# Second layer of a two-layer block: the transform back split into two 64-row blocks in two PSUM banks, and the input projection moved to one bank with four pixel buffers

## The chip, the core and the metric

The kernel runs on one core of a Trainium2 chip. The metric is the device time of one execution in microseconds (us). Engines are named as in the profile: PE is TensorE, PEld its weight loads, DVE is VectorE, ACT ScalarE, POOL GpSimd, SP SyncE. SBUF is the on-chip working memory; PSUM, in eight banks, is where products land.

## What is computed

Two layers act on an image batch x of shape (2, 384, 128, 128), each as x + layer(groupnorm(x)). The first layer is attention over channels; the change does not touch it. The second, cut to what matters:

```python
P = 8
t = jnp.einsum('bchw,oc->bohw', x, w_in)              # input projection, 384 -> 384
tp = t.reshape(b, hid, h // P, P, w // P, P)
tf = jnp.fft.rfft2(tp, axes=(3, 5))                   # 8x8 patches
tf = tf * fft_filter[None, :, None, :, None, :]
t = jnp.fft.irfft2(tf, s=(P, P), axes=(3, 5)).reshape(b, hid, h, w)
t = conv_general_dilated(t, w_dw, ..., feature_group_count=hid)   # 3x3, by channel
x1, x2 = (t[:, :hid // 2], t[:, hid // 2:])
g = jax.nn.gelu(x1, approximate=False) * x2
return jnp.einsum('bchw,oc->bohw', g, w_out)          # output projection, 192 -> 384
```

## The kernel before

Everything is float32; products that must be fast are split into a high and a low part in a format that PE takes in one pass (three matmuls for one), and the others are plain float32 matmuls, of which the trace shows two passes each (a load and a matmul for each pass).

The second layer works on chunks of eight image rows: 16 chunks for each of two images, and one more short step for each image's last row. The loop `over_slots` runs each engine's `slot(b, k, odd)` once per chunk, and each `slot` goes through eight positions j = 0 to 7. The order of the work on every engine is what stands in `slot`; tables give what else falls on which position (`OUT_AT`, `TAPS_AT`, `PRODUCT_AT` and so on). There are 2 x 16 x 8 = 256 blocks. A block is 8 rows by 16 pixels of all 384 channels, so two 8x8 patches, 128 pixels.

For block j PE and ACT do this:

- `project` (L1526 on, PE): nine matmuls, block j's 128 pixels against the 384 outputs, into bank j % 2 (`s1_ps`). Pixels are then on partitions. It waits until the copy of block j - 2 has emptied the bank.
- `keep_pixels` (L1603 on, ACT): copies that bank to `pixels[:, j % 2]`. It waits until `transform` of block j - 2 has read that buffer.
- `transform` (L1537 on, PE, at position j + 2): the 128x128 matrix `forward` takes the pixels to 128 coefficients, 384 columns wide, into bank 2.
- `filter_block` (DVE): multiplies bank 2 by the filter into `spectra[:, j % 2]`.
- `transform_back` (L1543 on, PE, at position j + 4): for each of three channel groups t the loaded operand is `spectra` (128 coefficients by 128 channels) and the streamed one is `inverse` (128 coefficients by 128 pixels); the three products go side by side into bank 3 (`inv_ps`). Channels are on partitions again. It waits for `filtered` of its block and for `u_written` of the block before.
- `write_window` (L1609 on, ACT, same position): copies bank 3 into the window `u`, from which the 3x3 convolution reads.

`inverse` holds both patches of the block: its rows 0 to 63 are the coefficients of the first patch and rows 64 to 127 those of the second, and the columns are ordered row, patch, pixel in the row. Where row and column are of different patches it holds zeros.

So at position j PE runs `project(j)`, `transform_back(j - 4)`, `transform(j - 2)`, and at positions 5, 7 and 1 also `project_out`: for each of its two output halves a matmul with 128 rows (L1560) and then one with 64 rows (L1564), where one half of the image rows uses partitions 0 to 63 and bank 6 and the other partitions 64 to 127 and bank 7. ACT runs `keep_pixels(j)`, `write_window(j - 4)`, and then centre taps, products, GELU, normalisation and the high parts of the next chunk's input, as the tables say. DVE carries 16 of the convolution's tap steps a chunk (L1767), the gate (L1775 to L1785), the filter (L1756) and the residual sums (L1801). POOL adds the taps of the third channel group and makes the low parts.

Of the kernel before, what the change touches and what calls it, by code (L numbers as in the profile page):

```python
# [35 lines left out]
P = 128  # L36
B = 2
CH = 384
T = CH // P
# [5 lines left out]
R = 8  # L45
CW = R * W
HALF = CW // 2
UR, UW = R + 2, W + 2
# [3 lines left out]
BLK = P // R  # L52
# [10 lines left out]
def after(engine, semaphore, value):  # L63

    if not isinstance(value, int) or value > 0:
        engine.wait_ge(semaphore, value)
# [116 lines left out]
def two_layers(nc, x, wqkv, wdw0, wproj, temperature, a1, a2, a3, a4, filt, win, wdw1, wout,  # L183
# [11 lines left out]
    with ExitStack() as whole:  # L195
# [3 lines left out]
        banks = whole.enter_context(nc.psum_tensor("banks", [P, 8, 512], F32))  # L199
# [36 lines left out]
        with ExitStack() as ctx:  # L236
            def sb(name, shape, dtype=F32):
                return ctx.enter_context(nc.sbuf_tensor(name, shape, dtype))

            def sem(name):  # L240
                return ctx.enter_context(nc.semaphore(name))
# [154 lines left out]
        with ExitStack() as ctx:  # L396
# [45 lines left out]
            u = sb("u", [P, QT, UR, UW])  # L442
# [503 lines left out]
        def late(name, shape, dtype=F32):  # L946
            return whole.enter_context(nc.sbuf_tensor(name, shape, dtype))
# [10 lines left out]
        forward, inverse = late("forward", [P, P]), late("inverse", [P, P])  # L958
# [390 lines left out]
        with ExitStack() as ctx:  # L1349
# [33 lines left out]
            x_high, x_low = high, low  # L1383

            xr = xs[:, 0:2]
            pixels = sb("pixels", [P, 2, CH])
            spectra = sb("spectra", [P, 2, CH])
            u = sb("f_u", [P, 2, T, UR, UW])
            y = xs[:, 2:4, 0:2, :]
            product = sb("f_product", [P, PRODUCTS, CW])  # L1390
            aside = xs[REST:2 * REST, 2, 2, :]
            s1_ps = [banks[:, i, 0:CH] for i in (0, 1)]
            coef_ps, inv_ps = banks[:, 2, 0:CH], banks[:, 3, 0:CH]
            acc = banks[:, 4:6, :].rearrange("p a n -> p (a n)")
            out_ps = [banks[:, i, :] for i in (6, 7)]

# [5 lines left out]
            pixels_kept = sem("f_pixels")  # L1402
            coef_ready = sem("f_coef")
# [38 lines left out]
            def transformed(b, k, j=0):  # L1442

                if not isinstance(k, int):
                    return True
                return b < B and (k < C if j >= 0 else 1 <= k <= C)
# [6 lines left out]
            def tail(c):  # L1453
                return isinstance(c, int) and c == C
# [67 lines left out]
            @block.tensor  # L1522
            def _(pe):
                pe.wait_ge(f_cleared, CLEARED)

                def project(b, k, odd, j):  # L1526
                    q = (b * C + k) * NBLK + j
                    if j == 0:
                        pe.wait_ge(xn_ready, (b * C + k + 1) * T)
                    after(pe, pixels_kept, q - 1)  # L1530
                    for t in range(T):
                        for i, (xp, w) in enumerate(((x_high, wi_high), (x_low, wi_high), (x_high, wi_low))):
                            last = nc.tensor.matmul(s1_ps[j % 2], xp[:, odd, t, j * P:(j + 1) * P], w[:, t, :],  # L1533
                                                    start=(t == 0 and i == 0), stop=(t == T - 1 and i == 2))
                    last.then_inc(s1_ready, 1)

                def transform(b, k, j):  # L1537
                    p = (b * C + k) * NBLK + j
                    pe.wait_ge(pixels_kept, p + 1)
                    after(pe, filtered, p)  # L1540
                    nc.tensor.matmul(coef_ps, forward[:], pixels[:, j % 2, :], start=True, stop=True).then_inc(coef_ready, 1)

                def transform_back(b, k, j):  # L1543
                    p = (b * C + k) * NBLK + j
                    pe.wait_ge(filtered, p + 1)
                    after(pe, u_written, p)
                    for t in range(T):
                        last = nc.tensor.matmul(inv_ps[:, t * P:(t + 1) * P], spectra[:, j % 2, t * P:(t + 1) * P],
                                                inverse[:], start=True, stop=True)
                    last.then_inc(inv_ready, 1)  # L1550

                def project_out(b, c, s, m):
                    g = b * NC + c
                    n = W if tail(c) else HALF
                    of = slice(m * P, (m + 1) * P)
                    if m == 0:
                        pe.wait_ge(gated, g + 1)
                    after(pe, summed, g * OUTS + 2 * m)
                    for h in range(1 if tail(c) else 2):
                        nc.tensor.matmul(out_ps[h][:, 0:n], wo[:, 0, of], y[:, s, 0, h * HALF:h * HALF + n], start=True, stop=False)  # L1560

                    for h in range(1 if tail(c) else 2):
                        own = slice(h * REST, (h + 1) * REST)
                        last = nc.tensor.matmul(out_ps[h][:, 0:n], wo[own, 1, of], y[own, s, 1, h * HALF:h * HALF + n],  # L1564
                                                start=False, stop=True)
                    last.then_inc(out_ready, 1)

                def slot(b, k, odd):
                    for j in range(NBLK):
                        if transformed(b, k):  # L1570
                            project(b, k, odd, j)
                        if opening(b, k) and j in (1, 3):
                            tensor[j // 2](pe)
                        if transformed(b, k, j - INV_LAG):
                            transform_back(b, k, j - INV_LAG)
                        if transformed(b, k, j - COEF_LAG):
                            transform(b, k, j - COEF_LAG)
                        if j in OUT_AT:
                            m, back = OUT_AT[j]
                            if chunk_at(b, k, back):  # L1580
                                project_out(*chunk_at(b, k, back), place(b, odd, back), m)
                over_slots(pe, slot)

            @block.scalar
            def _(act):
# [17 lines left out]
                def keep_pixels(b, k, j):  # L1603
                    q = (b * C + k) * NBLK + j
                    act.wait_ge(s1_ready, q + 1)
                    after(act, coef_ready, q - 1)
                    nc.scalar.copy(pixels[:, j % 2, :], s1_ps[j % 2]).then_inc(pixels_kept, 1)

                def write_window(b, k, s, j):  # L1609
                    p = (b * C + k) * NBLK + j  # L1610
                    g = b * NC + k
                    if j == 0:

                        after(act, tapped, (g - 1) * 2 * CHAIN)
                        after(act, window_ready, g)
                    act.wait_ge(inv_ready, p + 1)
                    at = 1 + j % NBLK * BLK
                    nc.scalar.copy(u[:, s, :, 2:UR, at:at + BLK], inv_ps.rearrange("p (t r w) -> p t r w", t=T, r=R)
                                   ).then_inc(u_written, 1)

                def wait_window(b, c):
# [246 lines left out]
```

## Time and profile before

| what | value |
|---|---|
| time, median of 3 runs | 3663.83 us (3662.97 to 3666.37) |
| the profiled execution, its own time | 3666.29 us |
| its span in the trace | 3664.5 us |
| PE busy over the span | 91% |
| DVE busy over the span | 89% |
| POOL busy over the span | 79% |
| ACT busy over the span | 76% |

The time is that of the device, the span runs from the first to the last instruction of the profiled execution. Busy time of PE counts a matmul from its start until its results are written, so neighbours in the pipeline overlap: a float32 matmul of 128 columns is listed with 275 ns and the next one starts 110 ns later. The pace of PE is therefore read from starts. A matmul that had to wait for its weights is listed from the moment it stood first in line, with the load's time in it. The rate of PE's clock that the throttle granted is listed with each stretch (1.00 is 2.4 GHz).

### The profile page before, as it was taken

The page shows a single profiled execution, that of the slowest core. Times are in us where ns is not written, and L with a number is a line of the kernel's source. Part 1 is how long each engine was busy: PE and PEld are TensorE (multiplying, and loading weights), DVE is VectorE, ACT ScalarE, POOL GpSimd, SP SyncE. Part 2 cuts the span into 40 slices and gives each one's busy share as a digit, 9 for nine tenths or more (in the row PEclk, how much of TensorE's full clock was granted, in tenths as well). Part 3 has the DMA queues.
Part 4 walks back from the last instruction along what each step waited for, and adds up shares of the span by engine and source line. Part 5 has one row for each costly group of instructions (what it writes and reads, how often), then busy time and mean ns, then how long its engine had stood idle before and what let it go on. Part 6 is the DMA issues. An engine that isn't in the chain of part 4 may idle for free. (4 is left out here: it accounts for less than half of the span.)

```text
span 3664.5 us, 55093 instructions
## 1 busy us (share of the span) xinstructions
PE 3337.1 (91%) x19304; PEld 2635.3 (72%) x19304; DVE 3265.4 (89%) x3386; ACT 2786.2 (76%) x3801; POOL 2885.1 (79%) x1288
## 2 busy tenths in 40 slices
PE   0499999999999999999999679999999998999996
PEld 0487777777787777777777558888777775777773
DVE  6769999999999999999999866665799998899998
ACT  0179999999999999999999722223888886788884
POOL 1159999999999999999999745554788886788884
PEclk9999999999999999999999789999999999999998
DMA  9712222121224222122221279998133343333332
GB/s 365 297 39 80 73 82 81 68 77 68 80 70 109 74 85 77 68 77 74 79 76 57 76 266 382 385 380 305 73 148 128 137 155 123 136 153 125 138 134 108
DMA packets 207762, 504.48 MB, mean 138 GB/s; under 512 B 13413, under 2 KB 96437, under 8 KB 207157
## 3 DMA queue, kind: packets, MB, share of 16 engines
q1 hardware_dynamic: 183572, 439.23, 32.8%
q10 hardware_dynamic: 16768, 58.83, 4.0%
q0 software_dynamic: 7200, 3.54, 0.5%
q8 instruction: 131, 2.15, 0.2%
q14 instruction: 91, 0.74, 0.1%
HBM read 310.45 MB, written 155.71 MB: 127 GB/s over the span
## 5 line engine op out<-in xcount | busy, mean ns | idle before, releaser
L907 DVE SCALAR_TENSOR_TENSOR banks<-u,taps,banks 128x1024 f32<-128x1024 f32 x1344 | 1638.9, 1283 | 49.6 <-ACT banks L731 43.7
L858 POOL TENSOR_TENSOR pool_y<-pool_y,product 128x1024 f32<-128x1024 f32 x512 | 1228.4, 2402 | 117.6 <-ACT product L731 75.1
L1713 POOL TENSOR_TENSOR p_x<-p_x,f_product 128x1024 f32<-128x1024 f32 (+1 forms) x272 | 616.4, 2266 | 187.7 <-ACT f_product L1627 137.4
L731 ACT ACTIVATE product<-u,taps 128x1024 f32<-128x1024 f32 x640 | 727.4, 1159 | 6.4 <-POOL pool_y L858 5.2
L609 PE MATMUL banks<-x_high,wq_high 128*128 128x512 f32 x1728 | 725.8, 420 | 0.1
L609 PE MATMUL banks<-x_high,wq_low 128*128 128x512 f32 x1728 | 686.2, 397 | 0.0
L609 PE MATMUL banks<-x_low,wq_high 128*128 128x512 f32 x1728 | 685.2, 397 | 0.0
L1767 DVE SCALAR_TENSOR_TENSOR banks<-f_u,taps,banks 128x1024 f32<-128x1024 f32 (+1 forms) x510 | 627.3, 1230 | 14.1 <-ACT banks L1627 4.1
L720 ACT ACTIVATE u<-banks,bias 128x512 f32<-128x512 f32 x576 | 399.9, 694 | 88.8 <-PE banks L609 86.4
L609 PEld LDWEIGHTS banks<-x_low,wq_high 128*128 128x128 f32 x1728 | 327.0, 189 | 79.7
L1241 POOL TENSOR_TENSOR low<-loaded,high 128x1024 fp32r<-128x1024 f32 x96 | 228.7, 2413 | 189.8 <-ACT high L1181 189.8
L609 PEld LDWEIGHTS banks<-x_high,wq_high 128*128 128x128 f32 x1728 | 327.3, 189 | 62.1 <-ACT u L720 1.4
L609 PEld LDWEIGHTS banks<-x_high,wq_low 128*128 128x128 f32 x1728 | 328.1, 190 | 60.7
L1533 PE MATMUL banks<-wi_high,high 128*128 128x384 f32 x768 | 318.4, 415 | 8.8 <-POOL low L1701 4.5
L1181 ACT CAST high<-loaded 128x1024 fp32r<-128x1024 f32 x96 | 94.4, 1047 | 284.3 <-DVE p_x L1334 217.5
L858 POOL TENSOR_TENSOR lead_y<-lead_y,product 128x1024 f32<-128x1024 f32 x128 | 307.3, 2401 | 0.0
L625 PE MATMUL banks<-u,lead_diag 128*128 128x256 f32 x1280 | 299.9, 380 | 0.0
L1627 ACT ACTIVATE f_product<-f_u,taps 128x1024 f32<-128x1024 f32 (+1 forms) x272 | 288.6, 1105 | 0.0
L625 PEld LDWEIGHTS banks<-u,lead_diag 128*128 128x128 f32 x1280 | 239.4, 189 | 44.4 <-ACT lead_y L783 7.8
L636 PE MATMUL banks<-identity,y 128*128 128x128 f32 x1536 | 243.4, 282 | 20.7 <-ACT qkT L775 13.8
L1533 PE MATMUL banks<-wi_high,low 128*128 128x384 f32 x768 | 261.1, 340 | 0.0
L1533 PE MATMUL banks<-wi_low,high 128*128 128x384 f32 x768 | 261.0, 340 | 0.0
(209 smaller groups left out, 6368.9 us busy)
## 6 DMA issues: line engine op xcount, KB each, us to landing
st_x<-in_x SPq DMA_DIRECT2D x32, 1536.0 KB, 11.4
loaded<-v_scratch SPq DMA_DIRECT2D x32, 1536.0 KB, 11.1
p_x<-in_x SPq DMA_DIRECT2D x32, 1536.0 KB, 14.0
x_scratch<-p_x ACTq DMA_DIRECT2D x32, 1536.0 KB, 13.0
loaded<-x_scratch SPq DMA_DIRECT2D x32, 1536.0 KB, 9.7
p_x<-x_scratch SPq DMA_DIRECT2D x30, 1536.0 KB, 6.8
out<-p_x SPq DMA_DIRECT2D x30, 1536.0 KB, 5.6
a_x<-in_x SPq DMA_DIRECT2D x29, 1536.0 KB, 7.2
```

Source lines behind the costliest of these rows:

```text
L609: last = nc.tensor.matmul(up[h], w[:, k, t * P:(t + 1) * P], xp[:, s, k, h * HALF:(h + 1) * HALF], start=(k == 0 and i == 0), stop=(k == T ...
L625: last = nc.tensor.matmul(image(lead_ps), lead_diag[:, i, :], u[:, LEAD, r + tap // 3:r + 2 + tap // 3, tap % 3:tap % 3 + W], start=(i == ...
L636: last = nc.tensor.transpose(turned[:, at_ * P:(at_ + 1) * P], y[:, d % 2, r * W:(r + 1) * W], identity[:])
L720: done = nc.scalar.activation(u[:, t, first:first + n, 1:1 + W], image(up[h][:, 0:n * W]), ACT.Identity, bias=bias[:, b, t:t + 1])
L731: return nc.scalar.activation(image(to), shifted(t, tap), ACT.Copy, scale=taps[:, t, tap:tap + 1])
L858: nc.gpsimd.tensor_tensor(to, to, product[:, ADDED.index((e, i)) % PRODUCTS], ALU.add).then_inc(pooled, 1)
L907: nc.vector.scalar_tensor_tensor(image(to), shifted(t, tap), taps[:, t, tap:tap + 1], image(acc[d % 2]), ALU.mult, ALU.add).then_inc(done, 1)
L1241: nc.gpsimd.tensor_tensor(low[:, s % 2, k], loaded[:, s % 2, k], high[:, s % 2, k].bitcast(F32), ALU.subtract).then_inc(v_split, 1)
L1533: last = nc.tensor.matmul(s1_ps[j % 2], xp[:, odd, t, j * P:(j + 1) * P], w[:, t, :], start=(t == 0 and i == 0), stop=(t == T - 1 and i == 2))
L1627: return nc.scalar.activation(rows_of(to, rows), shifted(t, s, tap, rows), ACT.Copy, scale=taps[:, t, tap:tap + 1])
L1713: nc.gpsimd.tensor_tensor(to, to, product[:, i % PRODUCTS, 0:height(c) * W], ALU.add).then_inc(pooled, 1)
L1767: nc.vector.scalar_tensor_tensor(rows_of(to, rows), shifted(t, s, tap, rows), taps[:, t, tap:tap + 1], rows_of(acc, rows), ALU.mult, ALU.a ...
```

## The change

`transform_back` leaves out the zeros. For each t it issues two matmuls in place of one: patch i's own 64 rows of `spectra` are loaded, its 64 rows of `inverse` and of these only its own 64 columns (eight runs of eight) are streamed, and the result goes to bank 2 + i, on all 128 channels. A block thus has six matmuls of 64 rows and 64 columns, of which neighbours use different halves of the array's rows and different banks, where it had three of 128 rows and 128 columns.

That takes banks 2 and 3, so the forward coefficients move to bank 1 and the input projection has bank 0 alone: `project(j)` now waits for the copy of block j - 1, not j - 2. The pixel buffers become four, and `keep_pixels(j)` waits for `transform` of block j - 4, not j - 2. `write_window` stays one copy of 384 numbers on each partition, read from two banks in turn in runs of eight.

```diff
-            pixels = sb("pixels", [P, 2, CH])
+            pixels = sb("pixels", [P, 4, CH])
...
-            s1_ps = [banks[:, i, 0:CH] for i in (0, 1)]
-            coef_ps, inv_ps = banks[:, 2, 0:CH], banks[:, 3, 0:CH]
+            s1_ps, coef_ps = banks[:, 0, 0:CH], banks[:, 1, 0:CH]
+
+            inv_ps = [banks[:, i, 0:T * R * R] for i in (2, 3)]
+            both = banks[:, 2:4, 0:T * R * R].rearrange("p i (t r w) -> p t r i w", t=T, r=R)
...
-                    after(pe, pixels_kept, q - 1)
+
+                    after(pe, pixels_kept, q)
...
-                            last = nc.tensor.matmul(s1_ps[j % 2], xp[:, odd, t, j * P:(j + 1) * P], w[:, t, :],
+                            last = nc.tensor.matmul(s1_ps, xp[:, odd, t, j * P:(j + 1) * P], w[:, t, :],
...
-                    nc.tensor.matmul(coef_ps, forward[:], pixels[:, j % 2, :], start=True, stop=True).then_inc(coef_ready, 1)
+                    nc.tensor.matmul(coef_ps, forward[:], pixels[:, j % 4, :], start=True, stop=True).then_inc(coef_ready, 1)
...
                     for t in range(T):
-                        last = nc.tensor.matmul(inv_ps[:, t * P:(t + 1) * P], spectra[:, j % 2, t * P:(t + 1) * P],
-                                                inverse[:], start=True, stop=True)
+                        for i in range(2):
+                            own = slice(i * R * R, (i + 1) * R * R)
+                            pixels_of = inverse[own].rearrange("p (r i w) -> p r i w", r=R, i=2)[:, :, i, :]
+                            last = nc.tensor.matmul(inv_ps[i][:, t * R * R:(t + 1) * R * R],
+                                                    spectra[own, j % 2, t * P:(t + 1) * P], pixels_of, start=True, stop=True)
...
-                    after(act, coef_ready, q - 1)
-                    nc.scalar.copy(pixels[:, j % 2, :], s1_ps[j % 2]).then_inc(pixels_kept, 1)
+                    after(act, coef_ready, q - 3)
+                    nc.scalar.copy(pixels[:, j % 4, :], s1_ps).then_inc(pixels_kept, 1)
...
-                    nc.scalar.copy(u[:, s, :, 2:UR, at:at + BLK], inv_ps.rearrange("p (t r w) -> p t r w", t=T, r=R)
+                    nc.scalar.copy(u[:, s, :, 2:UR, at:at + BLK].rearrange("p t r (i w) -> p t r i w", i=2), both
```

PE's order inside the loop, from the last products of one block's projection over the transforms to the next projection. Before:

```order
L1533 MATMUL banks<-wi_low,high 128x384
L1548 MATMUL banks<-inverse,spectra 128x128 [waits f_u_written,f_filtered]
L1548 MATMUL banks<-inverse,spectra 128x128 x2
L1541 MATMUL banks<-pixels,forward 128x384 [waits f_filtered,f_pixels]
L66 REGISTER_ALU
L1560 MATMUL banks<-p_x,wo 128x512 [waits f_summed]
L1560 MATMUL banks<-p_x,wo 128x512
L1564 MATMUL banks<-p_x,wo 128x512 x2
L66 REGISTER_ALU
L1533 MATMUL banks<-wi_high,high 128x384 [waits f_pixels]
```

And of the changed kernel, at the same place:

```order
L1536 MATMUL banks<-wi_low,high 128x384
L1554 MATMUL banks<-inverse,spectra 128x64 [waits f_u_written,f_filtered]
L1554 MATMUL banks<-inverse,spectra 128x64 x5
L1544 MATMUL banks<-pixels,forward 128x384 [waits f_filtered,f_pixels]
L66 REGISTER_ALU
L1566 MATMUL banks<-p_x,wo 128x512 [waits f_summed]
L1566 MATMUL banks<-p_x,wo 128x512
L1570 MATMUL banks<-p_x,wo 128x512 x2
L66 REGISTER_ALU
L1536 MATMUL banks<-wi_high,high 128x384 [waits f_pixels]
```

Nothing has moved: three matmuls have become six smaller ones at the same place (the shape is that of the output, 128 channels by 64 pixels), so PE goes from 128-row to 64-row matmuls and back once more in each block. The wait on `f_pixels` at the last row has the same name and is now for one block later.

ACT's order, at positions 1 and 2 of a chunk, is the same as well. Before:

```order
L1607 COPY pixels<-banks 128x384 [waits f_coef,f_s1]
L1616 REGISTER_ALU
L1618 COPY f_u<-banks 128x3x8x16 [waits f_inv]
L1594 ACTIVATE loaded<-loaded,gn 128x1024
L1598 ISA
L1601 CAST high<-loaded 128x8x8x16 [waits f_s1,f_normalised]
```

Of the changed kernel:

```order
L1613 COPY pixels<-banks 128x384 [waits f_coef]
L1624 COPY f_u<-banks 128x3x8x16 [waits f_inv]
L1600 ACTIVATE loaded<-loaded,gn 128x1024
L1604 ISA
L1607 CAST high<-loaded 128x8x8x16 [waits f_s1,f_normalised]
```

No copy and no activation has changed its place; the copy to `pixels` waits for an earlier transform (`f_coef`), and its wait for the projection (`f_s1`) stands on a register instruction just ahead of these rows.

## Rows read from the trace of the kernel before

**Rows 1.** The page: busy time of each engine over the span.
```profile
span 3664.5 us, 55093 instructions
PE 3337.1 (91%) x19304; PEld 2635.3 (72%) x19304; DVE 3265.4 (89%) x3386; ACT 2786.2 (76%) x3801; POOL 2885.1 (79%) x1288
```

**Rows 2.** Busy time by stretch, two chunks of the second layer.
```profile
core 0: us, PE busy (x) PEld busy (x) DVE busy (x) ACT busy (x) POOL busy (x), PEclk, DMA share, GB/s
2723.09:2755.70 32.61, 32.34 (x162) 24.07 (x161) 30.32 (x34) 26.61 (x35) 26.91 (x13) 1.00 0.37 145
2755.70:2788.39 32.69, 32.34 (x162) 24.08 (x161) 30.33 (x34) 26.63 (x35) 27.04 (x13) 1.00 0.37 144
```

**Rows 3.** Groups of instructions by line and shape, 2450 to 3664 us.
```profile
line engine op names shapes xcount | busy us, mean ns | idle before us <-releasers
...
L1548 PE MATMUL banks<-inverse,spectra 128*128 128x128 f32 x1536 | 214.1, 275 | 12.2 <-ACT f_u L1618 12.2
L1541 PE MATMUL banks<-pixels,forward 128*128 128x384 f32 x512 | 210.2, 492 | 13.6 <-DVE spectra L1756 13.6
...
L1618 ACT COPY f_u<-banks 128x384 f32<-128x384 f32 x256 | 130.8, 511 | 10.0 <-PE banks L1548 10.0
...
L1607 ACT COPY pixels<-banks 128x384 f32<-128x384 f32 x256 | 122.1, 477 | 162.1 <-PE banks L1541 150.4 <-PE banks L1533 11.4 <-issue 0.2
```

**Rows 4.** PE by time: a block without wait (start us, us).
```profile
2745.75 0.34 PE L1533 MATMUL banks<-wi_low,high 128*128 128x384 f32 x1
2745.92 0.83 PE L1548 MATMUL banks<-inverse,spectra 128*128 128x128 f32 x6
2746.59 0.81 PE L1541 MATMUL banks<-pixels,forward 128*128 128x384 f32 x2
2746.94 0.63 PE L1533 MATMUL banks<-wi_high,high 128*128 128x384 f32 x1
```

**Rows 5.** By time: from 128-row to 64-row matmuls and back.
```profile
2742.65 0.59 PE L1560 MATMUL banks<-p_x,wo 128*128 128x512 f32 x1
...
2743.17 0.30 PEld L1564 LDWEIGHTS banks<-p_x,wo 64*128 64x128 f32 x4 [0.76 <-issue]
2743.18 1.13 PE L1564 MATMUL banks<-p_x,wo 64*128 64x512 f32 x4
...
2744.23 0.19 PEld L1533 LDWEIGHTS banks<-wi_high,high 128*128 128x128 f32 x1 [0.76 <-issue]
2744.23 0.44 PE L1533 MATMUL banks<-wi_high,high 128*128 128x384 f32 x1
2744.34 0.19 PEld L1533 LDWEIGHTS banks<-wi_high,low 128*128 128x128 f32 x1
```

**Rows 6.** By time, first layer: loads of 128 columns between short matmuls.
```profile
202.24 0.19 PEld L596 LDWEIGHTS banks<-rows_low,wq_high 128*128 128x128 f32 x1
...
202.91 0.19 PEld L596 LDWEIGHTS banks<-rows_low,wq_high 128*128 128x128 f32 x1
```

**Rows 7.** By time, first layer: 48-column matmuls on two column halves.
```profile
2073.64 1.36 PEld L651 LDWEIGHTS banks<-qkT 128*48 128x48 f32 x32 [1.08 <-ACT qkT L775]
2073.64 1.52 PE L651 MATMUL banks<-qkT 128*48 128x48 f32 x32 [0.68 <-ACT qkT L775]
```

**Rows 8.** PE by time: the one block of a chunk that waits.
```profile
2736.64 0.83 PE L1548 MATMUL banks<-inverse,spectra 128*128 128x128 f32 x6
...
2737.66 0.63 PE L1533 MATMUL banks<-wi_high,high 128*128 128x384 f32 x1
...
2739.54 0.83 PE L1548 MATMUL banks<-inverse,spectra 128*128 128x128 f32 x6
2740.64 0.88 PE L1541 MATMUL banks<-pixels,forward 128*128 128x384 f32 x2 [0.27 <-DVE spectra L1756]
```

**Rows 9.** DVE by time, ahead of that wait.
```profile
2735.26 0.56 DVE L1756 TENSOR_TENSOR spectra<-banks,filt_sb 128x384 f32<-128x384 f32 x1 [1.15 <-PE banks L1541]
...
2739.94 0.56 DVE L1756 TENSOR_TENSOR spectra<-banks,filt_sb 128x384 f32<-128x384 f32 x1
```

**Rows 10.** ACT by time, positions 3 and 4.
```profile
2735.31 0.48 ACT L1607 COPY pixels<-banks 128x384 f32<-128x384 f32 x1 [1.08 <-PE banks L1541]
2735.69 0.52 ACT L1618 COPY f_u<-banks 128x384 f32<-128x384 f32 x1
2736.08 1.06 ACT L1679 ACTIVATE p_x<-p_x 128x1024 f32<-128x1024 f32 x1
2737.03 1.23 ACT L1594 ACTIVATE loaded<-loaded,gn 128x1024 f32<-128x1024 f32 x1
2738.21 0.48 ACT L1607 COPY pixels<-banks 128x384 f32<-128x384 f32 x1
```

## The prediction

> **What bounds the kernel now.** I read the page's busy times first: PE 91%, DVE 89%, so neither can be ruled out over the whole [rows 1]. The change is in the second layer, so the next view is busy time by stretch, over two chunks of it: of 32.61 and 32.69 us PE is busy for 32.34, DVE for 30.3, POOL for 27, ACT for 26.6, with PE's clock at 1.00, the level of 2.4 GHz [rows 2]. Busy PE need not be PE at its pace, so the third view is PE by time. Within a block without a wait one group follows the other at its own pace: from the last projection product (2745.75) to the first product of the forward transform (2746.59) is 0.84 us, in which six products of the transform back start 0.11 us apart [rows 4]. One block in each chunk waits, for DVE [rows 8]. So PE is the bound with one short exception per chunk, and what a block costs on PE is paid 256 times (the copies L1607 and L1618 count 256 blocks) [rows 3].
>
> **The sum, part 1: the transform back itself.** Six loads and six products per block become twelve and twelve, two at a time. What sets their pace?
> - Products: a float32 pass of 512 columns takes 0.43 us (four of them with 64 rows, two and two at once, fill 2743.28 to 2744.14) [rows 5]. So 128 columns take 0.107 us and 64 columns 0.053 us.
> - Loads: eight products of 128 columns in one pass each take only 0.053 us by that rate, and yet their loads stand (202.91 - 202.24) / 6 = 0.11 us apart [rows 6]. A load of 128 columns therefore takes 0.11 us and sets the pace wherever the product is shorter.
> - Halves: the load before a 64-row product takes as long as one before a 128-row product: the first after a change of height adds 0.10 us to its product, 0.44 against 0.34 for the 128-row one, and the second begins 0.11 us after the first [rows 5]. But the two halves load together: four loads take 0.30 us in all, where one is listed with 0.19.
>
> A pair of 64-row passes thus costs 0.11 us, as the single 128-row pass does now. Before, load and product were both 0.107; the change halves only the product, and the load, which still has 128 columns, stays. Six passes stay six passes at 0.11. Only behind the last pair something is won, 0.053 us.
>
> **Part 2: going to 64 rows and back.** The trace has this change of height in `project_out`. The last 128-row product starts at 2742.65 and streams until 2743.08; the first 64-row load starts at 2743.17, so 0.09 us later, and is not hidden (0.11). The 64-row products end streaming at 2744.14, and the load of the next 128-row product stands at 2744.23, again 0.09 us later and again in the open, 0.11 [rows 5]. Inside the layer's other steps the loads run under the product ahead. Each change of height costs 0.20 us of PE, and a block has two more of them.
>
> The path of a block from the last projection product to the first forward product: 0.17 for that product, 0.20 to 64 rows, 5 x 0.11 for the pairs, 0.05 for the last, 0.20 back to 128 rows: 1.17 us. Now it is 0.84. **That is 0.33 us more in each block, 2.6 us per chunk, 84.5 us over 256 blocks.**
>
> *A rule to weigh.* The rows say that a pair costs what one full pass did. The Trainium skill, "TensorEngine Tiling (Array Packing)", section "Theoretical Speedup", gives up to 2x where a small dimension is at most 64. By that the six passes would take half, and the change would save time; it is the rival on the other side below.
>
> **Part 3: waits that go.** In one block of each chunk the forward transform starts 1.10 us after the transform back (2739.54, 2740.64), not 0.67 (2745.92, 2746.59), and its first product is 0.07 longer: 0.50 us of waiting for DVE's filter [rows 4, 8]. DVE had been released by a forward transform at 2735.26 and then did a tap, the gate and the next filter until 2740.50, 5.2 us without a wait worth naming [rows 9]. With 0.33 us more in each of the two blocks in between, PE comes 0.66 later and the 0.50 disappears. 31 such waits are worth 15 us; DVE, with 30.3 us of work, has room in a chunk of 34.8.
>
> **Part 4: the bank and the buffers.** `project(j + 1)` now waits for the copy of block j. The copy takes 0.48 and the projection's next start comes, in the new order, (1.17 - 0.34) + 0.65 = 1.5 us after the block's last result, its load 0.3 earlier; so the copy must start within about 0.7 us of the projection's end. What is queued behind this wait on PE is everything, `project` being the first step of a position; ACT's work ahead of the copy decides. At position 4 of the present kernel ACT is busy until 2738.2 with the GELU and a normalisation, 1.4 us after the projection's end at 2736.8 [rows 10]. But that work began late because the copy before it waited 1.08 us for a forward transform [rows 10], and that is the wait that four buffers take away (150.4 us in all over the copies [rows 3]). The window copy can then start when the transform back ends, about 0.9 us after the projection's end in place of 1.8, so ACT gains 0.9 us, and PE comes 0.33 later: the lateness of 1.4 becomes about 0.2. At the other positions without `project_out` ACT is less late. I take the new wait at nothing; its cover is this 0.5 us of slack at position 4. Without it, see the first rival. The other bound is below zero: nothing more than the 0.50 of part 3 is there to be won on PE.
>
> The window copy reads two banks in runs of eight. The nearest rows are 477 ns for a plain copy and 511 ns for today's window copy [rows 3]; if it doubled to 1.0 us, ACT would carry 30.7 us of a chunk of 34.8, still under PE. Streaming `inverse` in runs of eight has no row; at twice the time a pair would be 0.107, just the load's pace, and only the last pair would show it: 0.05 us a block, 14 us.
>
> **Sum.** 84.5 - 15 = 69; at the start, between the images and at the end PE waits for others anyway (the waits of rows 3, with those of the projections), which I let swallow another 3. So 3666.3 + 66 = 3732 for the profiled execution; this one lies 2.5 us over the median, which gives **3730 us**.
>
> **Rivals.**
> 1. *The new wait bites.* ACT does not gain its 0.9 us, as the product steps wait for POOL or the GELU for its sums. Then position 4 costs (1.4 - 0.7) us and position 6 some 0.3: 1.0 us a chunk, 32 us, and 3762. For it: ACT's chain is dense; against: the 1.08 us it waits at position 3.
> 2. *Load and product in turn.* In the first layer 32 products of 48 columns, paired on two column halves, take 1.52 us, which is 0.08 a pair [rows 7]. By the rates above the load takes 0.04 and the product 0.04: there they follow one another. If row halves did so too, a pair would cost 0.11 + 0.053, and a block 0.05 x 5 and 0.05 at its edge more: 0.3 x 256 = 77, and 3806. Against it: with 512 columns the second 64-row products run on without a gap, so their loads were hidden under products of the same rows [rows 5]. The Trainium skill, "TensorE: Matmul & The Clock Gate", section "The mechanism", states that a load overlaps a running matmul only where its row group differs, which would make this rival true; rows 5 do not bear it out.
> 3. *No pairing in short products*, as if the twelve loads came one by one: 6 x 0.11 = 0.66 us a block more, 169 us, 3899. The four loads in 0.30 us speak against it.
> 4. *Faster.* Changing height costs nothing where the products are short, and the paired load takes half. Then a block has 0.17 + 5 x 0.054 + 0.05 = 0.50 in place of 0.84, and DVE's 30.3 us with its waits of about 0.5 would bound the chunk at 30.8: 1.9 us a chunk, 60 us, 3604. The point from which it decides: with the 0.20s in place a pair would have to cost under 0.045 us; without them, under 0.11. Both parts contradict rows 5 and 6.
> 5. *Nothing*: the changes of height cost little (say under 0.03 us each), pairs go at 0.11, and the one wait stays: 3664.
>
> **Chances.** Forecast (3710 to 3748) 0.60; rival 1 (to 3775) 0.14; rival 2 0.11; rival 3 or another slow one 0.05; rival 4 0.05; rival 5 0.05. The range reaches from 3700 to 3810 and takes in the forecast, rivals 1 and 2, 85 in 100. A measurement of this kernel can tell about 0.2% (7 us) from no change; faster by more than that 0.05, within it 0.05, slower by more 0.90.
>
> **What would show it.** Chunks of 34.8 us in the stretches, with PE listed as busy as now. By time on PE: the first 64-row load 0.09 us behind the end of the projection's stream, six pairs 0.11 apart, and the forward transform's load in the open; 1.17 us from the last projection product to it. The wait of the forward transform for DVE gone, and the copies' wait for the forward transform with it. Wrong if the pairs stand 0.05 or 0.16 apart, if the projection waits for `pixels`, or if no gap stands at the change of height.

## The result and the profile after

The changed kernel takes 3735.25 us (median of 4 runs, 3732.2 to 3739.15) against 3663.4 us: the ratio is 1.0196 with a 95% interval of 1.0178 to 1.0214, slower by 72 us. The forecast was 3730, the range 3700 to 3810. The profiled execution took 3734.52 us and spans 3732.7 us, 68.2 us more than that of before.

The page after, beside rows 1: PE's busy time has grown by 79 us, that of the others by less than 16.

```profile
span 3732.7 us, 58163 instructions
PE 3416.1 (92%) x20840; PEld 2637.6 (71%) x20840; DVE 3269.7 (88%) x3386; ACT 2801.8 (75%) x3801; POOL 2883.4 (77%) x1288
```

Busy time by stretch over two chunks, beside rows 2. The stretches run again from one chunk's first projection to the next one's:

```profile
core 0: us, PE busy (x) PEld busy (x) DVE busy (x) ACT busy (x) POOL busy (x), PEclk, DMA share, GB/s
2735.13:2769.96 34.83, 34.83 (x211) 24.17 (x209) 30.44 (x34) 27.07 (x36) 26.83 (x13) 1.00 0.35 135
2769.96:2804.78 34.82, 34.82 (x210) 24.16 (x209) 30.43 (x34) 27.09 (x36) 26.99 (x13) 1.00 0.35 136
```

A chunk takes 34.83 us where it took 32.61 and 32.69, and the clock is the same (1.00). From the starts of the projections in the two traces, 24 chunks, twelve in each image, run evenly, with a mean of 34.83 us where it was 32.67; they account for 51.7 of the 68.2 us. The other 16.5 us are the sum of 8.6 in the first three chunks, 8.2 where one image follows the other, 3.1 behind the start of the last chunk, and 3.4 less ahead of the first projection.

PE by time in a block that waits for nobody, beside rows 4:

```profile
2746.28 0.33 PE L1536 MATMUL banks<-wi_low,high 128*128 128x384 f32 x1
2746.54 0.89 PE L1554 MATMUL banks<-inverse,spectra 64*128 64x64 f32 x12
2747.36 0.91 PE L1544 MATMUL banks<-pixels,forward 128*128 128x384 f32 x2
```

and the loads of the same block:

```profile
2746.54 0.75 PEld L1554 LDWEIGHTS banks<-inverse,spectra 64*128 64x128 f32 x12 [0.24 <-issue]
2747.36 0.30 PEld L1544 LDWEIGHTS banks<-pixels,forward 128*128 128x128 f32 x2
```

The last projection product starts at 2746.28 and streams for 0.17 us; the first 64-row load stands at 2746.54, 0.09 us after that stream. Twelve loads fill 0.75 us, of which 0.19 is one load's listed length: (0.75 - 0.19) / 5 = 0.11 us from pair to pair. At the end the load for the forward transform stands at 2747.36, and its first product is listed 0.10 longer than in rows 4 (0.91 against 0.81 for the two), so its load is in the open. From the last projection product to the forward one's start of streaming that is 2747.36 + 0.11 - 2746.28 = 1.19 us, forecast 1.17, before 0.84.

What the engines wait for, 2450 to 3732 us, beside rows 3 and the projection's row of the kernel before, which rows 3 leave out:

```profile
L1533 PE MATMUL banks<-wi_high,high 128*128 128x384 f32 x768 | 318.4, 415 | 8.8 <-POOL low L1701 4.5 <-POOL p_x L1696 3.5 <-ACT pixels L1607 0.7
```

```profile
L1536 PE MATMUL banks<-wi_high,high 128*128 128x384 f32 x768 | 318.1, 414 | 17.8 <-ACT pixels L1613 13.4 <-POOL p_x L1702 3.5 <-POOL low L1707 0.8
L1544 PE MATMUL banks<-pixels,forward 128*128 128x384 f32 x512 | 234.8, 540 | 2.3 <-DVE spectra L1762 2.3
L1554 PE MATMUL banks<-inverse,spectra 64*128 64x64 f32 x3072 | 227.2, 281 | 3.5 <-ACT f_u L1624 3.5
...
L1624 ACT COPY f_u<-banks 128x384 f32<-128x384 f32 x256 | 128.5, 502 | 72.6 <-PE banks L1554 72.5
L1613 ACT COPY pixels<-banks 128x384 f32<-128x384 f32 x256 | 120.8, 472 | 124.5 <-PE banks L1536 124.5
```

The forward transform's wait for DVE has fallen from 13.6 to 2.3 us. The copies' wait for the forward transform (150.4 us in rows 3) is gone: they wait for their own projection now. The window copy, from two banks in runs of eight, takes 502 ns, before 511. The projection's wait for the copy has grown from 0.7 to 13.4 us in all. Against it stands the transform back's wait for the window copy, which has fallen from 12.2 (rows 3) to 3.5 us: PE's products wait for ACT's two copies 16.9 us where they waited 12.9.

### The profile page after: what moved, and what is told of

The parts are those of the page before. It is cut to its first block and busy times, and to the rows that moved or that the text cites. A ratio compares the mean times of both kernels' runs of the same rounds, so it can differ in the third digit from the quotient of the medians.

```text
span 3732.7 us, 58163 instructions
## 1 busy us (share of the span) xinstructions
PE 3416.1 (92%) x20840; PEld 2637.6 (71%) x20840; DVE 3269.7 (88%) x3386; ACT 2801.8 (75%) x3801; POOL 2883.4 (77%) x1288
## 5 line engine op out<-in xcount | busy, mean ns | idle before, releaser
L1241 POOL TENSOR_TENSOR low<-loaded,high 128x1024 fp32r<-128x1024 f32 x96 | 228.7, 2412 | 191.4 <-ACT high L1181 191.4
L1536 PE MATMUL banks<-wi_high,high 128*128 128x384 f32 x768 | 318.1, 414 | 17.8 <-ACT pixels L1613 13.4
L1762 DVE TENSOR_TENSOR spectra<-banks,filt_sb 128x384 f32<-128x384 f32 x256 | 142.4, 556 | 163.3 <-PE banks L1544 160.4
L1707 POOL TENSOR_TENSOR low<-loaded,high 128x1024 fp32r<-128x1024 f32 x93 | 221.3, 2382 | 65.6 <-ACT high L1607 65.6
```

Source lines behind the costliest of these rows:

```text
L1241: nc.gpsimd.tensor_tensor(low[:, s % 2, k], loaded[:, s % 2, k], high[:, s % 2, k].bitcast(F32), ALU.subtract).then_inc(v_split, 1)
L1536: last = nc.tensor.matmul(s1_ps, xp[:, odd, t, j * P:(j + 1) * P], w[:, t, :], start=(t == 0 and i == 0), stop=(t == T - 1 and i == 2))
L1707: nc.gpsimd.tensor_tensor(in_blocks(x_low[:, s, t, :]), blocked(loaded[:, s, t, :]), in_blocks(x_high[:, s, t, :]).bitcast(F32), ALU.subtr ...
```

## The experiments

**One part alone: bank and buffers.**

```diff
 # against the kernel before
-            pixels = sb("pixels", [P, 2, CH])
+            pixels = sb("pixels", [P, 4, CH])
...
-            s1_ps = [banks[:, i, 0:CH] for i in (0, 1)]
-            coef_ps, inv_ps = banks[:, 2, 0:CH], banks[:, 3, 0:CH]
+            s1_ps, coef_ps, inv_ps = banks[:, 0, 0:CH], banks[:, 1, 0:CH], banks[:, 2, 0:CH]
...
-                    after(pe, pixels_kept, q - 1)
+                    after(pe, pixels_kept, q)
...
-                    after(act, coef_ready, q - 1)
+                    after(act, coef_ready, q - 3)
```

> The kernel before with the new banks and four pixel buffers, but with its own transform back (three matmuls of 128 rows and 128 columns, one bank). Theory (all of the loss is the changes between 128 and 64 rows, the one bank costs nothing because ACT copies 0.9 us earlier): within 6 us of the kernel before, 3658 to 3670 us, chunks of about 32.7 us, no wait of the projection for pixels worth more than 0.3 us a chunk. Rival (the single bank makes the projection wait for ACT): about 1 us a chunk, 3695 us. If the whole loss came from the bank: 3735 us.

Measured: 3664.36 us against 3663.59, ratio 1.0001 (0.9991 to 1.0011). Bank and buffers together cost nothing that shows; the 72 us come with the transform back. In this run a steady chunk is 32.5 us, even shorter than before. The projection's wait for the copy was expected at no more than 0.3 us a chunk. It is 13.8 us in 9 waits over the layer, 0.4 a chunk, and all of it lies in the first chunks (6.4) and between the images (7.4); in the steady chunks there is none.

**One part undone: the buffers.**

```diff
 # against the changed kernel
-            pixels = sb("pixels", [P, 4, CH])
+            pixels = sb("pixels", [P, 2, CH])
...
-                    after(act, coef_ready, q - 3)
+                    after(act, coef_ready, q - 1)
```

> The changed kernel with two pixel buffers in place of four. Theory (the four buffers are what hides the wait for the single bank): the copy now waits for the forward transform, which ends some 1.66 us after the projection, and ends itself at 2.2 us, where the next projection's load could stand at 1.16: 1.1 us of waiting in each of the five blocks of a chunk without an output projection, 5.4 us a chunk, 3905 us. Rival (the buffers do nothing): 3735 us.

Measured: 3885.73 us, ratio 1.0594 (1.0569 to 1.0619), 150 us above the changed kernel. Who waits, over 160 us of it (us in total, times, longest):

```profile
ACT pixels L1613 <- PE banks L1544: 47.1, 24, 2.4
PEld banks L1536 <- ACT pixels L1613: 27.6, 24, 1.2
```

The ring that was expected: the copy waits for the forward transform and the projection's load for the copy. The price was put 20 us too high: it comes to 39.2 us a chunk (starts of the projections), where 40.2 had been expected, as each of the five blocks without an output projection costs 0.9 us more and not 1.1. The four buffers are what makes the single bank bearable.

**The same number of small matmuls, without the change of height.**

```diff
 # against the changed kernel
-                            own = slice(i * R * R, (i + 1) * R * R)
-                            pixels_of = inverse[own].rearrange(...)
+                            pixels_of = inverse[:].rearrange(...)
...
-                                                    spectra[own, j % 2, t * P:(t + 1) * P], pixels_of, ...
+                                                    spectra[:, j % 2, t * P:(t + 1) * P], pixels_of, ...
```

> The changed kernel, but each of the six matmuls of a block takes all 128 rows of spectra and of inverse (the zeros are multiplied again), with 64 columns as now: no change of height, no pairing. Theory (a pass costs its load, 0.11 us, whatever the columns streamed): 0.17 + 12 x 0.11 = 1.49 us from the last projection product to the forward one, 0.32 over the changed kernel, 3735 + 82 = 3817 us, with passes 0.11 apart. Rival (a pass costs its columns, 0.05 us): 0.17 + 12 x 0.055 = 0.83 us, as before the change, about 3655 us. Rival (the loss lies in the number of matmuls, not in the height): 3735 us.

Measured: 3812.87 us, ratio 1.0409 (1.0392 to 1.0426). A block of it, PE by time:

```profile
2715.05 0.34 PE L1536 MATMUL banks<-wi_low,high 128*128 128x384 f32 x1
2715.22 1.45 PE L1553 MATMUL banks<-inverse,spectra 128*128 128x64 f32 x12
2716.50 0.54 PE L1544 MATMUL banks<-pixels,forward 128*128 128x384 f32 x1
```

Twelve passes of 64 columns take (2716.50 - 2715.22) / 12 = 0.107 us each. By their columns they would take 0.053, at the rate of rows 5. A pass costs its load, and without pairing there are twelve of them. A steady chunk is 37.47 us, 0.33 a block above the changed kernel, where 0.32 had been expected.

**128 columns streamed again, in 64-row pairs.**

```diff
 # against the changed kernel
-            inv_ps = [banks[:, i, 0:T * R * R] for i in (2, 3)]
-            both = banks[:, 2:4, 0:T * R * R].rearrange("p i (t r w) -> p t r i w", t=T, r=R)
+            inv_ps = [banks[:, i, 0:CH] for i in (2, 3)]
+            both = banks[:, 2:4, 0:CH].rearrange("p i (t k r w) -> p k t r i w", t=T, k=2, r=R)[:, 0]
...
-                            pixels_of = inverse[own].rearrange("p (r i w) -> p r i w", r=R, i=2)[:, :, i, :]
+                            pixels_of = inverse[own].rearrange("p (r i w) -> p i r w", r=R, i=2)
```

> The changed kernel, but each 64-row product of the transform back streams all 128 columns of inverse (own patch's columns and the zeros), as before the change; the pairs, the changes of height and the number of instructions stay. The window copy then reads 64 of the 128 columns of each group, for the second patch the wrong ones, so the output's second patches are not computed. Theory (the load of 128 columns sets the pace, 0.11 us, and 128 columns take 0.107): only the last pair is longer, by 0.053 us a block, 256 x 0.053 = 14 us, 3749 us. Rival (the columns streamed set the pace, so the change did save something there): 6 x 0.053 = 0.32 us a block, 82 us, 3817 us.

Measured: 3744.19 us (3742.67 to 3748.71), ratio 1.0222 (1.0208 to 1.0236), 9 us above the changed kernel, where 14 had been expected. This kernel leaves the second patch of each block out of its output; the number and the shapes of its matmuls and copies are as described. PE by time:

```profile
2741.79 0.94 PE L1554 MATMUL banks<-inverse,spectra 64*128 64x128 f32 x12
2742.66 0.91 PE L1544 MATMUL banks<-pixels,forward 128*128 128x384 f32 x2
```

From the first 64-row product to the forward one it takes 0.87 us, in the changed kernel 0.82 (2746.54 to 2747.36). Twice the streamed columns cost 0.05 us a block; by the steady chunks, 35.25 us against 34.83, it is 0.053. The expected price stands there, and outside the steady chunks it is not paid in full. Dropping the zero columns, the purpose of the split, is worth just that.

**The number of changes of height, with everything else equal.** Two runs in which one of the three channel groups uses 128 rows again: the last one (two changes of height a block, as in the changed kernel) or the middle one (four).

```diff
 # against the changed kernel; t == 2 in the first run, t == 1 in the second
-                            own = slice(i * R * R, (i + 1) * R * R)
+                            own = slice(0, P) if t == 2 else slice(i * R * R, (i + 1) * R * R)
```

> The changed kernel, but of the three channel groups of a block the last (t = 2) is done with 128 rows in its two matmuls, the first two in 64-row pairs: the same two changes of height a block as in the changed kernel, and four passes one by one in place of two pairs. Theory (0.11 us a pass or pair): 2 x 0.11 = 0.22 us a block more, 56 us, 3791 us.

> As the run before it, with the middle group (t = 1) and not the last one done with 128 rows: the same loads and products in number and shape, but four changes of height a block in place of two. Theory (a change of height costs 0.20 us): 2 x 0.20 x 256 = 102 us over the run with the last group at 128 rows, 3893 us. Rival (a change costs nothing by itself where the products are short): equal to it, 3791 us.

Measured: 3786.55 us (1.0335, 1.0319 to 1.0351) and 3855.81 us (1.0522, 1.0506 to 1.0538). The first is as expected. First the last group at 128 rows, then the middle one:

```profile
2751.50 1.25 PE L1554 MATMUL banks<-inverse,spectra 64*128 64x64 f32 x12
2752.59 0.86 PE L1544 MATMUL banks<-pixels,forward 128*128 128x384 f32 x2
```

```profile
2750.01 1.40 PE L1554 MATMUL banks<-inverse,spectra 64*128 64x64 f32 x12
2751.34 0.91 PE L1544 MATMUL banks<-pixels,forward 128*128 128x384 f32 x2
```

The second kernel is 69 us slower with the same twelve loads and twelve products a block, so a change of height costs by itself. But it is 69 / 512 = 0.135 us a change, not 0.20, and 0.143 in the steady chunks (38.97 against 36.68 us, 16 changes). The miss is one of counting: 0.20 is what passes from the end of one stream to the start of the next. Between two short passes 0.06 of that would pass anyway, since a load takes 0.11 and the product over it only 0.05. So 0.20 - 0.06 = 0.14 is extra, and the steady chunks agree with it. The prediction of the changed kernel did not have this fault, as it added up the path and not a price per change.

**Sharing the changes of height.** The transform back moved behind the output projection's 64-row matmuls.

```diff
 # against the changed kernel
-                        if transformed(b, k, j - INV_LAG):
+                        if transformed(b, k, j - INV_LAG) and j not in OUT_AT:
                             transform_back(b, k, j - INV_LAG)
...
                                 project_out(*chunk_at(b, k, back), place(b, odd, back), m)
+                            if transformed(b, k, j - INV_LAG):
+                                transform_back(b, k, j - INV_LAG)
...
-            spectra = sb("spectra", [P, 2, CH])
+            spectra = sb("spectra", [P, 4, CH])
...
-                    after(dve, inv_ready, p - 1)
+                    after(dve, inv_ready, p - 3)
```

> The changed kernel with the transform back moved, at positions 5, 7 and 1, behind the 64-row matmuls of the output projection, so that in three blocks of eight both share one change to 64 rows and one back; four buffers for spectra, so that the filter does not wait for the later transform. Theory (a change of height costs 0.20 us): 96 blocks save 0.40 us each, 38 us, about 3697 us. Rival (the changes of height cost nothing and the loss is in the pairs themselves): 3735 us.

Measured: 3732.55 us, ratio 1.0191 (1.0174 to 1.0208): no gain over the changed kernel, where 38 us were expected. The waits of PE's products over 300 us (2700 to 3000) show what took half of it:

```profile
PE banks L1544 <- DVE spectra L1764: 5.5, 9, 0.7
```

The wait of the forward transform for the filter behind the gate, which the slower blocks had covered, is back once a chunk, and longer (0.6 us). By the third projection product of each position, which stands clear of the changes of height, positions 7 and 1 are 0.40 and 0.25 us shorter than in the changed kernel and position 5 is 0.40 longer; a steady chunk is 34.60 us, where 33.63 would be the full gain. The next run takes the wait away.

> The previous run that shares changes of height (transform back behind the output projection's 64-row matmuls at positions 5, 7 and 1, four spectra buffers), now with the filter inside the gate as well. In that run two of the three steps were 0.33 and 0.45 us shorter and the third, position 5, was 0.4 us longer, as the forward transform there waited 0.66 us for the filter behind the gate. Theory (a change of height costs 0.20 us and that wait ate a third of the gain and more): the wait goes, a chunk goes from 34.6 to 33.9 us, about 3710 us. Rival (position 5 is long for another reason): 3732 us.

Measured: 3716.26 us, ratio 1.0143 (1.0127 to 1.0158), 19 us less than the changed kernel. Expected were about 3710, the rival 3732, so the wait was indeed position 5's, and 6 us are missing. A chunk is 34.0 us, 0.84 less than in the changed kernel, where three times 0.40 would be 1.20. The full 0.40 is there at position 7; at positions 1 and 5 it is 0.26 and 0.20. The trace shows what holds those two. First position 1, then position 5:

```profile
2701.48 0.55 DVE L1764 TENSOR_TENSOR spectra<-banks,filt_sb 128x384 f32<-128x384 f32 x1
2702.15 0.30 PEld L1544 LDWEIGHTS banks<-pixels,forward 128*128 128x128 f32 x2 [0.20 <-issue]
```

```profile
2717.71 0.69 DVE L1797 TENSOR_TENSOR p_x<-p_x 64x512 f32<-64x512 f32 x1
2718.52 0.30 PEld L1566 LDWEIGHTS banks<-p_x,wo 128*128 128x128 f32 x2 [0.55 <-issue]
```

At position 1 the forward transform's load, idle for 0.20 us, comes 0.12 us after the filter's end (2702.03). At position 5 the output projection's first load, idle for 0.55 us, comes 0.12 us after the end of the gate's last product (2718.40), which the filter put ahead of it has made later. The releasers are read from the order of the ends and from the waits in the code; no run tested them.

**Does something beat both kernels?** The one wait of the kernel before can be removed by itself. Two ways, and both together.

```diff
 # against the kernel before: four buffers, two banks as they were
-                    after(act, coef_ready, q - 1)
-                    nc.scalar.copy(pixels[:, j % 2, :], s1_ps[j % 2]).then_inc(pixels_kept, 1)
+                    after(act, coef_ready, q - 3)
+                    nc.scalar.copy(pixels[:, j % 4, :], s1_ps[j % 2]).then_inc(pixels_kept, 1)
```

> The kernel before, its two banks for the projection and its transform back, with four pixel buffers as the only change. Theory (PE sets the chunk, and its one wait comes from DVE's chain of tap, gate and filter, in which ACT's copies have no part): no change, 3660 to 3667 us, although ACT's waits for the forward transform go. Rival (ACT's late copies hold PE back somewhere): the wait of 0.5 us a chunk goes, 3648 us.

Measured: 3654.89 us against 3662.03, ratio 0.9978 (0.9968 to 0.9988), between the two expectations. The theory, that ACT's copies have no part in the wait, missed. ACT has a part in DVE's chain: the gate waits 0.16 us for its GELU in the kernel before (DVE by time, the row between those of rows 9):

```profile
2737.17 1.22 DVE L1775 TENSOR_TENSOR p_x<-banks,p_x 128x1024 f32<-128x1024 f32 x1 [0.16 <-ACT p_x L1679]
```

In the trace of this run that wait, 6.5 us over the layer before, is gone, and a steady chunk is 32.50 us in place of 32.67. 0.16 x 32 is 5 us of the 7. The remaining 2 fit the place where one image follows the other (2.2 us shorter in the profiled executions); that is a reading of one trace of each.

```diff
 # against the kernel before; gate cut in two functions, its code unchanged
                         if j == GATE_AT and chunk_at(b, k, 2):
-                            gate(*chunk_at(b, k, 2), place(b, odd, 2))
+                            gate_main(*chunk_at(b, k, 2), place(b, odd, 2))
...
                         if transformed(b, k, j - COEF_LAG):
                             filter_block(b, k, j - COEF_LAG)
+                        if j == GATE_AT and chunk_at(b, k, 2):
+                            gate_rest(*chunk_at(b, k, 2), place(b, odd, 2))
```

> The kernel before, with DVE's order changed at position 4: the filter of the block stands behind the gate's first product (1.22 us) and ahead of its two half products (1.4 us), not behind all three. Theory: the filter ends 1.4 us earlier, the forward transform of position 5 no longer waits, and the gate still ends before the output projection asks for it: 0.5 to 0.6 us less a chunk, 32.1 us, 15 to 18 us less in all, about 3647 us. Rival (the later end of the gate makes the output projection wait instead): no change, 3664 us.

Measured: 3649.44 us, ratio 0.9963 (0.9949 to 0.9976). DVE by time there, beside rows 9:

```profile
2738.03 1.23 DVE L1775 TENSOR_TENSOR p_x<-banks,p_x 128x1024 f32<-128x1024 f32 x1 [0.17 <-ACT p_x L1679]
2739.17 0.55 DVE L1756 TENSOR_TENSOR spectra<-banks,filt_sb 128x384 f32<-128x384 f32 x1
2739.75 0.69 DVE L1785 TENSOR_TENSOR p_x<-p_x 64x512 f32<-64x512 f32 x1
2740.47 0.69 DVE L1789 TENSOR_TENSOR p_x<-p_x 64x512 f32<-64x512 f32 x1
```

and PE, beside rows 8:

```profile
2740.39 0.83 PE L1548 MATMUL banks<-inverse,spectra 128*128 128x128 f32 x6
2741.06 0.81 PE L1541 MATMUL banks<-pixels,forward 128*128 128x384 f32 x2
```

From transform back to forward transform it is 0.67 us, where rows 8 have 1.10: the wait is gone, and the gate, ending at 2741.16, still comes before the output projection. A steady chunk is 32.16 us, expected 32.1.

> The kernel before with both: the filter between the parts of DVE's gate (alone 3649 us against 3662) and four pixel buffers (alone 3655 us). Theory (both shorten the same wait of the forward transform, and with the filter's place changed none is left): no more than the first alone, 3649 us, to 3645 if the 0.08 us left at one position goes too. Rival (they act in different places): 12.6 + 7 us, 3642 us.

Measured: 3643.34 us (3641.65 to 3644.49) against 3664.53, ratio 0.9943 (0.9929 to 0.9957). It is the best version, 21 us under the kernel before, and somewhat better than the stronger part alone (ratios 0.9943 and 0.9963, intervals that overlap). That lies below the theory's 3645 to 3649 and near the rival's 3642, in which the parts act in different places. The traces bear the rival out: of what the buffers add to the moved filter, 0.07 us is in each steady chunk and 3.4 us in the first three chunks. Its steady chunk has no wait on PE left:

```profile
2617.80:2649.89 32.09, 32.09 (x163) 23.99 (x161) 30.33 (x34) 26.85 (x36) 26.89 (x13) 1.00 0.37 142
```

## Why the prediction held, point by point

- **PE is the bound.** Held. PE is busy for all of 34.83 us in a chunk, DVE for 30.4, and no product of PE waits for another engine there.
- **Six paired passes cost what six full ones did.** Held: 0.11 us from pair to pair. Shown by two runs: the same passes with 128 rows take 0.107 each, one by one, and 128 columns in place of 64 cost 0.05 us a block. The load is the price of a pass, it takes 0.11 us with 64 rows as with 128, and the split leaves its 128 columns alone.
- **Two more changes of height, 0.20 us each along the path.** Held: 1.19 us of path against 1.17. That the change of height is the cause is shown by the two runs that differ in nothing else, 69 us for 512 changes. The extra price of a change depends on what it replaces: 0.14 us between short passes.
- **The wait for DVE goes, 15 us.** Held: from 13.6 to 2.3 us by the waits listed. In a chunk, 8 x 0.345 - 0.6 = 2.2 us, forecast 2.1. By the third projection product, a position without an output projection went from 2.90 to 3.24 us, so the block's price is 0.345 rather than 0.33; position 5 was 6.46 where its like at 1 and 7 were 5.87, so the wait was 0.6 rather than 0.5.
- **The single bank costs nothing.** Right as a sum, wrong in its parts; this is the step that missed. The prediction took the new wait of the projection for the copies at nothing, and named it as a sign of being wrong. There is one, 13.4 us of PE's products in the whole layer (9 times, up to 3.0 us; 0.7 before): 6.9 us of it before 2632 us, in the first chunks, and 6.5 between 3080 and 3200, where one image follows the other, and none in the steady chunks. For these the reasoning held: all five positions without an output projection take 3.24 us and all three with one 6.21. And the buffers give something that the prediction did not see, as it passed over the gate's wait for the GELU (0.16 us) in DVE's chain: on the kernel before they alone are worth 7 us (0.9978), and with the single bank this goes to nothing (1.0001). The steady chunks of those two runs are alike (32.50 and 32.50 us), so the bank costs about 8 us at the edges and the buffers pay it. That the two cancel is luck, and nothing in the prediction leads to it.
- **The edges swallow a few us.** Held in size: of the 66 us forecast, 51 fall to the 24 steady chunks (24 x 2.14) and 15 to the rest; measured were 51.7 and 16.5. At the full 0.345 us the 64 blocks of the rest would cost 22. What the prediction let go at the edges was 3 us of waits that swallow the new cost; the measured sum holds the bank's new waits as well, so its nearness is no proof of the parts.
- **The rivals.** *The new wait bites* did so only at the edges, not at position 4, as the rows below show. *Load and product in turn* falls with the pace of 0.11. "TensorE: Matmul & The Clock Gate", section "The mechanism", of the Trainium skill lets a load overlap a product only where their row groups differ. The traces do not agree: the pairs at 0.11 and the 512-column products of rows 5 overlap with loads for the same rows, so for this kernel the measurement decides against it. *No pairing* falls with the same pace: twelve loads one by one are what the run with 128 rows has, and it is 78 us slower even without a change of height. *Faster* needed the load to shrink, and it did not. *Nothing* needed changes of height of under 0.03 us each, and even between short passes they are 0.135.

Position 4 of the changed kernel by time, beside rows 10:

```profile
2748.82 1.23 ACT L1600 ACTIVATE loaded<-loaded,gn 128x1024 f32<-128x1024 f32 x1
...
2749.52 0.34 PE L1536 MATMUL banks<-wi_low,high 128*128 128x384 f32 x1
2749.95 0.47 ACT L1613 COPY pixels<-banks 128x384 f32<-128x384 f32 x1
```

The projection's last product ends at 2749.86 and the copy starts at 2749.95, just as ACT ends its normalisation: ACT, 1.4 us late in the kernel before, is 0.09 late, forecast 0.2. The copy ends at 2750.42, and the next projection's load stands at 2751.03.

## What to carry to other kernels

Before zeros are cut out of a matmul, ask whether the pass is paid for by its load or by its columns: with 128 columns loaded and at most 128 float32 columns streamed it was the load here, 0.11 us for a full pass as for a pair of half height, and the split saved nothing on it. Every place where PE goes from 128 to 64 rows or back left a gap of 0.09 us and one load of 0.11 us in the open, so small blocks between full-height ones should be kept at full height, or gathered into one stretch. And a cost that covers an old wait gives it back when it is removed: the shared changes of height brought 3 us, within the noise, until the filter was moved, and 19 then, and on the kernel before, moving that filter was the better change.

## What the runs showed that was not expected

- Moving a 0.55 us filter between two parts of the gate on DVE, without any less work, takes 0.37% off the kernel, with the four buffers 0.57%.
- The window copy from two banks in runs of eight is no slower than from one bank (502 against 511 ns), and streaming `inverse` in runs of eight shows no price, though one of up to twice the columns' time would be hidden under the loads of all pairs but the last: the pairs stand 0.11 apart.
- At a position without `project_out`, two pixel buffers with one bank cost 0.9 us a block (4.13 us from projection to projection against 3.24).
